# A fused decoder layer on one core: inverse softmax sums and their products taken earlier in the self-attention stage

**Profiler page.** How to read it: one execution, slowest core, us unless ns; L and a number is a source line. 1 busy time by engine, 2 the same in 40 slices (tenths; PEclk the granted TensorE clock), 3 DMA queues, 4 the chain that set the end, 5 groups by cost and what they waited for, 6 DMA issues and landing times.

```text
span 688.2 us, 17375 instructions
## 1 busy us (share of the span) xinstructions
PE 655.2 (95%) x5588; PEld 617.5 (90%) x5588; DVE 420.4 (61%) x1066; ACT 430.3 (63%) x1635; POOL 395.1 (57%) x400
## 2 busy tenths in 40 slices
PE   8998999999989999999988999999999999999997
PEld 7896778887768989999888999999999999999997
DVE  4767878887766778999974652424333334333675
ACT  4546778787788877777764654545555454545463
POOL 8314666766666656777863991899729400001772
PEclk9999999999999999999999999999999999999999
DMA  8558545554505992000311343355525111111352
GB/s 253 169 131 245 152 122 134 143 140 132 153 9 187 384 384 95 30 32 31 105 72 55 110 153 107 115 177 186 185 87 177 54 46 46 46 47 51 117 161 84
DMA packets 95186, 87.82 MB, mean 128 GB/s; under 512 B 31899, under 2 KB 86901, under 8 KB 95125
## 3 DMA queue, kind: packets, MB, share of 16 engines
q1 hardware_dynamic: 85749, 60.86, 28.8%
q0 software_dynamic: 7776, 26.09, 11.6%
q10 hardware_dynamic: 1600, 0.15, 0.2%
HBM read 49.84 MB, written 37.22 MB: 127 GB/s over the span
## 4 chain that ended last, share of the span: by engine, by line
PE 65%; DVE 14%; issue 6%; ACT 6%; POOL 4%; DVEq 0%; POOLq 0%; ACTq 0%
PE PQ L288 15%; PE PQ L289 14%; PE PQ L290 14%; PE PQ L939 4%; POOL prob L597 3%; PE PQ L881 3%; ACT prob L1408 3%; PE PQ L1130 2%; PE PQ L1131 2%; PE PQ L1132 2%; PE PQ L861 2%; DVE ptl L1533 2%; PE PQ L927 2%; DVE negm L1841 2%; PE PQ L1186 1%
## 5 line engine op out<-in xcount | busy, mean ns | idle before, releaser
L1533 DVE TENSOR_TENSOR htl<-PQ,hth 128x512 fp32r<-128x512 f32 x112 | 74.5, 688 | 122.6 <-ACT hth L1239 122.5
L1494 ACT ACTIVATE PQ<-PQ,b_all 128x256 f32<-128x256 f32 x160 | 65.0, 444 | 109.6 <-PE PQ L290 108.3
L288 PE MATMUL PQ<-wts,hth 128*128 128x256 f32 x448 | 126.1, 281 | 2.0 <-DVE htl L1533 1.9
L289 PE MATMUL PQ<-wts,hth 128*128 128x256 f32 x448 | 123.9, 276 | 0.0
L290 PE MATMUL PQ<-wts,htl 128*128 128x256 f32 x448 | 123.8, 276 | 0.0
L1408 ACT ACTIVATE prob<-PQ,negm 128x77 f32<-128x77 f32 x240 | 74.6, 364 | 26.2 <-DVE negm L1841 25.9
L1320 ACT ACTIVATE prob<-PQ,negm 128x64 f32<-128x64 f32 (+1 forms) x256 | 83.8, 353 | 7.7 <-DVE negm L1666 5.1
L290 PE MATMUL PQ<-fxh,wts 128*128 128x256 f32 x320 | 88.4, 276 | 0.0
L288 PE MATMUL PQ<-fxh,wts 128*128 128x256 f32 x320 | 88.3, 276 | 0.0
L289 PE MATMUL PQ<-fxl,wts 128*128 128x256 f32 x320 | 88.3, 276 | 0.0
L288 PEld LDWEIGHTS PQ<-wts,hth 128*128 128x128 f32 x448 | 84.2, 188 | 2.7 <-DVE htl L1533 1.9
(11 more groups left out here) (244 smaller groups left out, 1990.7 us busy)
## 6 DMA issues: line engine op xcount, KB each, us to landing
slots<-zeros SPq DMA_DIRECT2D x16, 1024.0 KB, 10.3
raw<-in_L_ffn_exp_w_dram POOLq DMA_DIRECT2D x16, 1024.0 KB, 5.7
Q<-turned_q SPq DMA_DIRECT2D x96, 64.0 KB, 2.3
K<-turned_k SPq DMA_DIRECT2D x48, 128.0 KB, 2.5
xf_sb<-slots SPq DMA_DIRECT2D x22, 256.0 KB, 2.6
slots<-y_sb SPq DMA_DIRECT2D x20, 256.0 KB, 2.2
turned_q<-flat_q SPq DMA_DIRECT2D x32, 128.0 KB, 2.4
turned_k<-flat_k SPq DMA_DIRECT2D x8, 512.0 KB, 3.1
```

Of the source, the lines that this page charges most:

```text
L288: pe.matmul(o, lh, rh, start=start, stop=False)
L289: pe.matmul(o, lh, rl, start=False, stop=False)
L1494: nc.scalar.activation(half, half, ACT.Gelu, bias=b1_all[:, at:at + 1]).then_inc(f["act"], 1)
L1533: return dve.tensor_tensor(o, whole, high.bitcast(F32), ALU.subtract)
```

**Timings so far.**

- median of 3 runs: 698.97 us (689.39, 699.58, 698.97)
- the profiled execution: 689.92 us, its span 688.2 us
- granted TensorE clock, mean: 0.993
- PE busy: 655.2 us, 95% of the span
- ACT busy: 430.3 us, 63%
- DVE busy: 420.4 us, 61%
- POOL busy: 395.1 us, 57%

**Computes.**

```python
x = x + attn(layernorm(x))                 # 16 heads of 16, window of 64 keys back
x = x + xattn(layernorm(x), ctx)           # 16 heads of 64, 77 keys
x = x + ffn(layernorm(x))                  # shared 1024-wide MLP + top 2 of 8 experts

def attn(x):
    q, k, v = x @ Wq.T, x @ Wk.T, x @ Wv.T           # heads of 16
    k_win, v_win = last 64 rows up to and with the own one (63 initial rows ahead of row 0)
    scores = einsum("blhd,blwhd->blwh", q, k_win) * 16 ** -0.5
    return einsum("blwh,blwhd->blhd", softmax(scores, axis=2), v_win) @ Wo.T
```

**Change tried.** On DVE, `inverse_sums(4t)` now stands ahead of `peaks(4t + 1)`, and `inverse_sums(4t + 2)` ahead of `peaks(4t + 3)`. On POOL, `normalize(4t)` stands ahead of `first_values(t)`, whose wait on POOL's own product counter goes from 4t to 4t + 1 to match, and `normalize(4t + 2)` goes between the high and the low part of the heads' output. No instruction is added or taken away.

```diff
--- before.py
+++ after.py
@@ -607,7 +607,7 @@
             own, prev = (slice(0, HB), slice(HB, P)) if u == 0 else (slice(HB, P), slice(0, HB))
             pool.wait_ge(a["v"], C + t // 2 + 1)
             pool.wait_ge(a["pv"], C + 4 * (t - 2) + 2)
-            pool.wait_ge(a["nrm"], C + 4 * t)
+            pool.wait_ge(a["nrm"], C + 4 * t + 1)
             pass_waits(pool)
             pool.tensor_copy(V0[u][own, :], V1[0:HB, t % 4, :]).then_inc(a["v0"], 1)
             pool.wait_ge(a["v0"], C + t + 1)
@@ -621,8 +621,8 @@
             if is_tile(t - 1):
                 normalize(4 * t - 1)
             if is_tile(t):
+                normalize(4 * t)
                 first_values(t)
-                normalize(4 * t)
             if is_tile(i + 4):
                 inverse_deviation(stats, a["ln"], i + 4)
             if i >= NT - 3 and i % 2 == 1:
@@ -634,11 +634,12 @@
                 pool.wait_ge(a["op"], C + t - 1)
                 pass_waits(pool)
                 pool.tensor_copy(oth[:, :, :, :], whole[:, :, :, :]).then_inc(a["oh"], 1)
+            if is_tile(t):
+                normalize(4 * t + 2)
+            if is_tile(t - 1):
                 pool.wait_ge(a["oh"], C + t)
                 pass_waits(pool)
                 pool.tensor_tensor(otl[:, :, :, :], whole[:, :, :, :], oth[:, :, :, :].bitcast(F32), ALU.subtract).then_inc(a["ol"], 1)
-            if is_tile(t):
-                normalize(4 * t + 2)
 
         sweep_self_attention(self_attention)
 
@@ -1721,8 +1722,8 @@
             if i == NT + 1:
                 first_peak(2)
             if is_tile(t):
+                inverse_sums(4 * t)
                 peaks(4 * t + 1)
-                inverse_sums(4 * t)
             if odd and p < NT // 2:
                 queries_low_part(p)
             if is_tile(t - 2) and t - 2 < NT - 1:
@@ -1737,11 +1738,10 @@
             if is_tile(t - 1):
                 gathered(t - 1)
             if is_tile(t):
+                inverse_sums(4 * t + 2)
                 peaks(4 * t + 3)
             if odd and p < NT // 2:
                 keys_low(p)
-            if is_tile(t):
-                inverse_sums(4 * t + 2)
             if i == NT - 1:
                 early_low(0, first_x)
             if i == NT:
```

**Predicted.** PE, busy 95% of the span, was taken as the bound, so only its stops could be won: 1.24 - 0.63 = 0.6 us a pair, six pairs 3.6 us, from median 698.97 to 695.4 us; range 683 to 701.

**After the run.** The edit saved 0.75% of the run time.

| | before | after |
|---|---|---|
| median of 21 runs | 695.19 us (687.82 to 699.58) | 689.08 us (682.67 to 693.70) |
| ratio, runs of the same state | | 0.9925, 95% interval 0.9899 to 0.9951 |
| profiled execution, span | 688.2 us | 684.8 us |

The ratio leaves out runs over 1.5% above the fastest of their kernel. By it the change makes the kernel 0.75% faster, 5.2 us of 695.19, between 3.4 and 7.0. The forecast was 3.6 us, and within 2%.

A forecast was written before the change was run, and what follows sets the result against it.

The forecast's parts named there:

- PE's stops: Four late starts on PE per pair of tiles, 0.37 + 0.35 + 0.28 + 0.24 = 1.24 us of 19.07.
- What is late next: Three new PE stops once everything moves forward; about 0.63 us comes back, leaving a gain of 0.6 us a pair.
- Stop (a): PE's scores of step 1, even iteration, wait for ACT's exponentials of the tile before; 0.15 to 0.2 us.
- Stop (b): The output waiting on DVE's eviction shrinks to about 0.15 us; the transpose behind it stops 0.13 for step 3's product.
- fourth stop: PE's output at 102.62 waits for DVE's eviction, 0.17 us idle; costs about 0.24 us from start to start.
- Stop (c): PE's transpose waits for POOL's product of step 1, late behind copies and L575; 0.15 to 0.2 us.
- head: Start of the stage: second tile's step 0 product 0.5 us earlier, step 1's about 0.5 later; counted as nothing.
- likeliest case: A gain of 0.6 us a pair, -1.5 to -6 us in all; 693 to 697.5 or 684 to 688.4; chance 0.50.
- all stops go: Rival: all 1.24 us of each of six pairs and 1.0 behind are won, -8.4, time 690.6; chance 0.10.
- Two levels: Whole-run times of the kernel before lie at 689.39 or about 699 us; nothing in the change chooses between them.
- POOL's queue takes it all back: Rival: step 1's product is 0.5 us or more late, or gaps lengthen; time 698.97, give or take 1.5; chance 0.27.
- Slower by the port: Rival: POOL's low part or product holds DVE's L1611 by 0.7 us, 12 times; +4.8, time 703.8; chance 0.13.

The follow-up runs named there:

- e5: The whole change plus POOL's power of the variance moved behind the product of step 1; pair 18.28 us, ratio 0.992 against the kernel before.
- e2: Only the step 0 moves on DVE and POOL, against the kernel before; pair 19.15 us, ratio 1.000.
- e4: Only POOL's order changed, DVE's as in the kernel before; pair 19.43 us, ratio 0.998.
- e9: The kernel before run again, unchanged; pair 19.07 us, stage 157.57 us, experts' units 219.35 us.
- e6: The whole change plus value copies and power moved behind the product of step 1; pair 20.50 us, ratio 1.015 against the kernel before.
- e1: Only the step 2 moves on DVE and POOL, against the kernel before; pair 18.66 us, ratio 0.997.
- e10: The kernel before run once more, unchanged, on the same chip; pair 19.07 us, stage 158.65 us, experts' units 219.35 us.
- e11: The whole change with the power behind the product, plus six 256-byte transfers ahead of each even tile's key loads; pair 24.3 to 26.1 us, ratio 1.074.
- e8: The whole changed kernel run again, unchanged; pair 18.46 us with two longer (18.91, 18.68), ratio 0.992 against the kernel before.

**Why the prediction was right.**

**PE's stops.** Right. The 1.24 us of a pair were the stops I listed; the three on POOL's even products went, as said. That one pair stands for all six was too simple: they differ by up to 0.7 us (above), and gained from 0.55 to 0.78 each.

**What is late next.** Right in place and nearly in size. Stop (a), scores on the exponentials: transpose to scores 0.64 us (135.80 to 136.44), 0.49 in the kernel before, so 0.15 for 0.15 to 0.2. Stop (b): scores to output are 0.77 (136.48 to 137.25); they were 0.92 in the kernel before (120.78 to 121.70), with the fourth stop of 0.24 in it, so 0.68 without, and 0.09 is left, with 0.18 at the transpose, for 0.15 and 0.13. Stop (c): 0.18 (the pair fell by that in e5, and 0.17 goes in iteration 12 of the changed kernel) for 0.15 to 0.2. In sum 0.60 by these rows, 0.63 in the forecast. The pair gained 0.61 for 0.6.

**The sum.** 3.85 for 3.6 in the six pairs: the first of them gained 0.78. The term that was mis-sized is the head, counted as nothing and 0.64 us in the trace (granted clock 0.90 in both). This rests on single profiles: the head of the kernel before took 17.58, 17.67 and 18.74 in its three, that of the changed one 16.94 and 16.78. In its second tile, counted from the first product of each trace, the product of step 0 came 0.91 us earlier (I had said 0.5), that of step 1 0.29 later (0.5), and that of step 2 1.10 earlier, which takes out one more stop of the even iteration; I had let the late product of step 1 eat all of it. The tail was 0.09 for 0. The stage gained 4.58 us for 3.6, the runs 5.2 (3.4 to 7.0).

**The level.** The forecast of 695.4 took the median of three runs as its base. Of 21 runs the median of the kernel before is 695.19, and that of the changed one 689.08: it lies in the range, 6.3 us below the point, and more than half of that is the base. It lies in neither of the two stretches that I gave the likeliest case (693 to 697.5 and 684 to 688.4), and nearer to the 690.6 of the rival "all stops go" than to 695.4. So the time says nothing for the mechanism, and that it fell in so wide a range is no proof; the pair and its rows are. "Two levels" was too simple: several stretches of the later stages have two lengths each, and their sums fill the range between.

**POOL's queue takes it all back.** The mechanism is real (e2, e4, e5), its size in the whole change is 0.18 us a pair and not 0.5. POOL's product came later than PE wanted it by that much only.

**All stops go.** No. With (c) gone (e5) the pair is 18.28, and 0.42 us of waits on ACT's exponentials and what hangs on them, (a) and (b), is left of the 1.24.

**Slower by the port.** The collision is there, smaller than priced, and no cost of it can be seen. L1612 in the odd iteration, and its line:

```profile
134.73 0.66 DVE L1612 TENSOR_SCALAR xn<-X,stats 128x256 f32<-128x256 f32 x1
```

```profile
L1612 DVE TENSOR_SCALAR xn<-X,stats x16: 401/408/660, 18.4 to 153.2; 128x256 f32<-128x256 f32 x16
```

It took 0.66 us while the low part ran from 134.50 to 135.24, 0.25 more than its 0.40, and so in five odd iterations; in even ones it starts as the low part ends and stays at 0.40. In each of the five it ends 0.15 us behind the low part (135.39 here), as L1601 in the earlier trace rows ended 0.16 behind POOL's product of 184.69 to 185.73. The maximum behind it was done at 136.18 and ACT's exponentials start at 136.26, so little of the 0.3 to 0.4 us to spare was left. The Trainium skill's page "SBUF — State Buffer", section "Who interferes with whom", has a DVE instruction in a two-port mode and a GpSimd instruction exclude each other for the whole instruction; the trace agrees in that DVE's ends just behind POOL's each time, and doesn't show in which mode L1612 runs. In the other direction it shows less: the product at 119.08 met the last 0.22 us of L1611 (118.92 to 119.30) and took 0.08 longer, so "the later one for the rest of the earlier" holds for DVE here and not for POOL. A hold-up costs only if the result is wanted. That it costs nothing here is argued from the timeline and the length of the pair; no run took the collision away.

**What showed each step.** What the prediction named as signs of the gain is in the trace: 0.35 to 0.36 between output and transpose, 18.46 us, an idle gap before L597 of step 0, none before L601 of step 1, PE's transpose waiting for L601. So is the port's sign, L1612 (L1611 before) over 0.5 us.

**What to carry to other kernels.**

When an engine's order is turned round, write down the new queue behind the moved step and the due time of each item in it: here the idle gap that the copies had filled came back as a stop one item later, and moving one 0.55 us instruction behind the product took that stop away. A move on the producer and one on the consumer have to be costed together; here, in the repeated pair, one alone lost 0.36 us, the other won 0.22, and both won 0.61. And where whole times scatter by more than the effect, read the repeated period of the stage from the profile: it told 0.08 us from nothing when the ratio's interval was 4 us wide. Then look at the periods that aren't typical too: in e4 the pairs at the end won back most of what the middle ones lost, and showed why.

**What the runs showed of the hardware.**

**Matmuls of one size have two speeds at full clock.** The granted clock was 1.00 in all of these stretches. The experts' 128x256 products on PE from 430 to 500 us (count, busy us, mean ns) in the kernel before, and in the same kernel again (e9):

```profile
L290 PE MATMUL PQ<-fxh,wts 128*128 128x256 f32 x101 | 27.9, 276 | 0.0
```

```profile
L290 PE MATMUL PQ<-fxh,wts 128*128 128x256 f32 x98 | 27.3, 279 | 0.0
```

276 ns by the record and a mean of 0.1134 us from start to start (distances under 0.2 us), or 279 and 0.1156, and the units 215.33 or 219.35 us, with no wait ahead of these products in either. e6 has the first speed, the changed kernel and all other runs the second (219.3 to 219.7). Four us of the scatter of the kernel before lie here. The kernel before had both, so it goes with the execution; its cause stays open.

**Half clock in the middle of busy work.** The kernel before had the granted clock at 0.65 and 0.66 of full, a mixture of the two levels 2.4 and 1.2 GHz, in two short stretches, from 256 to 260 and from 350 to 355 us; the changed kernel ran the same work, at 251 to 255 and 343 to 348, at 1.00. The first window in before and after (us, PE, PEld, DVE, ACT, POOL busy, granted clock, DMA share, GB/s):

```profile
256.00:260.00 4.00, 4.00 (x21) 3.73 (x20) 2.13 (x8) 2.47 (x15) 3.40 (x4) 0.65 1.09 393
```

```profile
251.00:255.00 4.00, 4.00 (x32) 3.90 (x32) 3.72 (x10) 3.58 (x24) 3.39 (x4) 1.00 1.08 390
```

PE had been busy for 11.5 of the 13 us ahead of the first, and for as many in e9, where the clock stayed at 1.00. The cross-attention took 139.5 us with such a stretch (before, e1, e10) and 138.0 without (after, e2, e9, the latter the kernel before). Cause open; as the kernel before took both lengths, it is no effect of the change.

**Tiny transfers are dear in a queue.** Six of 256 bytes took 3.69 us of SP to issue at the least (e11), 0.61 each, where a key load of 128 KB takes 0.43. The loads behind them took longer as well, 1.57 us and more for three; but single issues are slow without them too (three key loads took 2.26 us at 85.23 in e5), so this part isn't shown to be theirs.

**A load lands late now and then.** Key loads land 2.1 to 2.6 us after issue as a rule, and single ones took up to 4.5 (e8), in kernels of either order. Where the loads have only 0.6 us to spare, as in e5, this lengthens a pair.
